# Two attentions with loops of their own, and projected tiles staged unrounded in SBUF

**Trace summary.** The page is one execution under the profiler, slowest core; times in us unless marked ns, Lnnn a source line. Parts: engine busy times, 40 slices in busy tenths (PEclk is TensorE's granted clock), DMA queues, the critical chain, the costliest instruction groups (busy, mean ns, idle before and its releaser), DMA issues. The chain is left out here.

```text
span 1805.2 us, 25992 instructions
## 1 busy us (share of the span) xinstructions
PE 1543.5 (86%) x8898; PEld 1163.3 (64%) x8898; DVE 1039.5 (58%) x2284; ACT 642.7 (36%) x1528; POOL 437.4 (24%) x575
## 2 busy tenths in 40 slices
PE   6899989999995699738986787972999999999995
PEld 4677767777764487625654465651777777777773
DVE  2354544555564365526674767756766666666657
ACT  3344444444442211114553455544322222222212
POOL 1353443444443154315553000100000000000004
PEclk9999999999985799856676798986999999999997
DMA  4101101100000756232222520103221212222207
GB/s 163 36 1 60 60 3 60 60 26 35 25 25 29 248 169 184 91 100 52 60 71 82 198 47 24 24 24 118 92 70 65 67 63 67 67 69 69 70 13 187
DMA packets 74333, 134.06 MB, mean 74 GB/s; under 512 B 8662, under 2 KB 47592, under 8 KB 73448
## 3 DMA queue, kind: packets, MB, share of 16 engines
q1 hardware_dynamic: 72488, 124.16, 21.0%
q0 software_dynamic: 1728, 8.39, 2.4%
HBM read 94.78 MB, written 33.55 MB: 71 GB/s over the span
## 5 line engine op out<-in xcount | busy, mean ns | idle before, releaser
L1767 PE MATMUL ffn_GU<-x2h,ffn_hi 128*128 128x512 f32 x704 | 277.7, 394 | 3.4 <-issue 3.4
L1767 PE MATMUL ffn_GU<-x2l,ffn_hi 128*128 128x512 f32 x704 | 275.1, 391 | 0.0
L314 POOL TENSOR_TENSOR sa_probs<-sa_probs,sa_inverse 128x128 f32<-128x128 f32 (+3 forms) x256 | 179.2, 723 | 280.6 <-DVE sa_inverse L284 280.6
L249 ACT ACTIVATE sa_probs<-sa_S,sa_shift 128x128 f32<-128x128 f32 (+3 forms) x256 | 132.9, 524 | 197.9 <-DVE sa_shift L277 192.6
L236 DVE COPY sa_probs_t<-sa_T 128x128 f32<-128x128 f32 (+2 forms) x192 | 88.4, 487 | 182.2 <-PE sa_T L196 182.1
L475 PE MATMUL sa_projected<-xh,wh 128*128 128x512 f32 x384 | 162.4, 423 | 35.4 <-DVE xl L583 12.2
L1783 PE MATMUL Y<-ffn_hi,ffn_hh 128*128 128x512 f32 x352 | 144.3, 410 | 11.5 <-DVE ffn_raw L1997 3.9
L1876 ACT ACTIVATE ffn_gate<-ffn_GU,ffn_scales 128x512 f32<-128x512 f32 x44 | 30.4, 690 | 345.9 <-PE ffn_GU L1767 345.9
L1767 PEld LDWEIGHTS ffn_GU<-x2h,ffn_hi 128*128 128x128 f32 x704 | 132.7, 188 | 31.7 <-issue 3.6
L475 PE MATMUL sa_projected<-xh,wl 128*128 128x512 f32 x384 | 152.9, 398 | 0.0
L475 PE MATMUL sa_projected<-xl,wh 128*128 128x512 f32 x384 | 152.6, 397 | 0.0
(11 more groups left out here) (240 smaller groups left out, 3039.8 us busy)
## 6 DMA issues: line engine op xcount, KB each, us to landing
ffn_raw<-in_ffn SPq DMA_DIRECT2D x66, 512.0 KB, 3.7
wraw<-in_wqkv SPq DMA_DIRECT2D x24, 512.5 KB, 4.8
scratch_o_hi<-oh SPq DMA_DIRECT2D x8, 512.0 KB, 2.6
scratch_o_lo<-ol SPq DMA_DIRECT2D x8, 512.0 KB, 3.0
woraw<-in_wo SPq DMA_DIRECT2D x8, 512.0 KB, 4.9
oh_t<-scratch_o_hi SPq DMA_DIRECT2D x8, 512.0 KB, 4.7
ol_t<-scratch_o_lo SPq DMA_DIRECT2D x8, 512.0 KB, 6.0
x_t<-in_x SPq DMA_DIRECT2D x8, 512.0 KB, 6.4
```

Of the source, the lines that this page charges most:

```text
L249: act.activation(A.probs[:, s % RING, j, 0:n], A.S[:, j, 0:n], ACT.Exp, bias=A.shift[:, s % RING, j:j + 1], scale=-1.0, accum_out=A.sums[: ...
L314: last = pool.tensor_tensor(p, p, A.inverse[:, u % RING, j:j + 1].broadcast_to((P, n)), ALU.mult)
L1767: last = pe.matmul(bank, w[s][m][:, c * P:(c + 1) * P], x[:, c, at], start=(n == 0), stop=(n == len(terms) - 1))
```

**Timings so far.**

| what | us |
|---|---|
| median of 3 runs | 1804.22 |
| profiled execution, own time | 1806.94 |
| profiled execution, span | 1805.2 |
| TensorE matmuls busy | 1543.5 (86%) |
| VectorE busy | 1039.5 (58%) |
| ScalarE busy | 642.7 (36%) |
| GpSimd busy | 437.4 (24%) |

**Computes.**

```python
def _L0_attn_ref(x, Wq, bq, Wk, bk, Wv, bv, Wo, bo):
    q = (x @ Wq.T + bq).reshape(b, l, h, hd).transpose(0, 2, 1, 3)     # k and v alike
    scores = jnp.einsum('bhqd,bhkd->bhqk', q, k) / math.sqrt(hd)
    scores = jnp.where(causal, scores, -jnp.inf)
    att = jax.nn.softmax(scores, axis=-1)
    out = jnp.einsum('bhqk,bhkd->bhqd', att, v)
    return out.transpose(0, 2, 1, 3).reshape(b, l, d) @ Wo.T + bo

def attention(qkv_in, qkv_w, pos):      # 16 heads of 16, q and k turned by rope
    scores = jnp.einsum('bqhd,bkhd->bhqk', q, k) / np.sqrt(HD)
    scores = jnp.where(mask, scores, -1e30)
    return jnp.einsum('bhqk,bkhd->bqhd', jax.nn.softmax(scores, axis=-1), v)
```

**Modification.** The shared attention functions are split in two sets. In the self-attention (fused) the scores of all four heads of a unit are made in one run, and the projection has 15 steps, the third product in three pieces. ScalarE writes each projected tile with its bias to the SBUF buffer vt as float32, and copies q and k from there to the upper part; VectorE subtracts that from the same buffer, not from PSUM. In the cross-attention the probabilities stay unnormalised: GpSimd makes the inverse sums of a unit and spreads each over 32 columns, TensorE turns them, ScalarE copies them to SBUF, and VectorE multiplies the unit's output by them in place of ScalarE's copy of it. The matching edits of ScalarE's and VectorE's cross loops, of waits and of buffer names are left out.

```diff
+def cross_buffers(sb, ps, sem, tag):
+    A = attention_buffers(sb, ps, sem, tag)
+    A.spread = sb(f"{tag}_spread", [P, RING, H4, 32], F32)
+    A.inverse_t = sb(f"{tag}_inverse_t", [P, RING, P], F32)
+    A.ON = [ps(f"{tag}_ON{r}", [P, 2, P], F32) for r in range(2)]
+    A.spread_ready = sem(f"{tag}_spread_ready")
+    A.inverse_turned = sem(f"{tag}_inverse_turned")
+    A.inverse_lifted = sem(f"{tag}_inverse_lifted")
+    A.normed = sem(f"{tag}_normed")
...
+def score_products(pe, A, Q, g, u, heads):
+    b, qb = u // QB, u % QB
+    n, q0 = (qb + 1) * P, b * SEQ + qb * P
+    for term, (q, k) in enumerate(Q.terms):
+        for j in heads:
+            if term == 0:
+                since(pe, A.exp_done, g, H4 * UNITS, H4 * (u - 1) + j + 1)
+            at = 32 * j
+            last = pe.matmul(A.S[:, j, 0:n], q[at:at + 32, q0:q0 + P],
+                             k[at:at + 32, b * SEQ:b * SEQ + n], start=(term == 0),
+                             stop=(term == len(Q.terms) - 1), skip_group_check=True)
+    last.then_inc(A.scores_ready, 1)
...
+def fused_tensor(pe, A, Q, before, C, g, ended=False, beside=nothing, inputs_ready=nothing, values_ready=nothing):
+    for s in range(PV_LAG if ended else UNITS):
+        late = None if ended and s >= T_LAG else behind(g, s, T_LAG)
+        if not ended:
+            inputs_ready(g, s)
+            score_products(pe, A, Q, g, s, range(H4))
+        for pair in range(2):
+            beside(2 * s + pair)
+            if late:
+                gt, u = late
+                pe.wait_ge(A.probs_ready, gt * 2 * UNITS + 2 * u + pair + 1)
+                turn_pair(pe, A, C, gt, u, pair)
+            if pair == 0 and (at := behind(g, s, PV_LAG)):
+                values_ready(*at)
+                go, u = at
+                since(pe, A.out_hi, go, UNITS, u)
+                since(pe, A.out_lo, go, UNITS, u)
+                value_products(pe, A, A.O[:, 0:P], go, u, Q.v if s >= PV_LAG else before.v)
...
+                since(act, A.turned, g, H4 * UNITS, H4 * (s - RING) + 2 * pair + 2)
+                exponentials(act, A, g, s, PAIRS[pair])
+            if pair == 1 and (at := behind(g, s, PV_LAG)):
+                (go, u), ro = at, r if s >= PV_LAG else 1 - r
+                act.wait_ge(A.pv_done, go * UNITS + u + 1)
+                if u == 0:
+                    out_free(go, ro)
+                act.copy(out_hi[ro][:, u * P:(u + 1) * P], A.O[:, 0:P]).then_inc(A.out_hi, 1)
...
+        heads = slice(2 * pair, 2 * pair + 2)
+        dve.wait_ge(A.exp_done, g * H4 * UNITS + H4 * s + 2 * pair + 2)
+        dve.reciprocal(A.inverse[:, s % RING, heads], A.sums[:, s % RING, heads]).then_inc(A.inverse_ready, 1)
+    for s in range(PV_LAG if ended else UNITS):
+        late = None if ended and s >= T_LAG else behind(g, s, T_LAG)
+        if not ended:
+            dve.wait_ge(A.scores_ready, g * UNITS + s + 1)
+            extrema(dve, A, C, s, range(H4), scale)
+        beside(2 * s)
+        if late:
+            for j in (0, 1):
+                lift(dve.tensor_copy, A, *late, j, dve)
+        if not ended:
+            inverses(s, 0)
+        if at := behind(g, s, PV_LAG):
+            (go, u), ro = at, r if s >= PV_LAG else 1 - r
+            dve.wait_ge(A.out_hi, go * UNITS + u + 1)
+            if u == 0:
+                out_free(go, ro)
+            where = slice(u * P, (u + 1) * P)
+            dve.tensor_tensor(out_lo[ro][:, where], A.O[:, 0:P], out_hi[ro][:, where].bitcast(F32),
+                              ALU.subtract).then_inc(A.out_lo, 1)
+        if not ended:
+            inverses(s, 1)
+        if late:
+            lift(dve.tensor_copy, A, *late, 2, dve)
+        beside(2 * s + 1)
...
+def cross_tensor(pe, A, Q, before, C, g, ended=False):
     for s in range(PV_LAG if ended else UNITS):
         late = None if ended and s >= T_LAG else behind(g, s, T_LAG)
         for pair in range(2):
             if not ended:
+                score_products(pe, A, Q, g, s, PAIRS[pair])
+            at = behind(g, s, PV_LAG) if pair == 0 else None
+            if at:
+                go, u = at
+                since(pe, A.normed, go, UNITS, u - RING + 1)
+                pe.wait_ge(A.spread_ready, go * UNITS + u + 1)
+                pe.transpose(A.ON[u % RING][:, 1, :], A.spread[:, u % RING].rearrange("p h n -> p (h n)"),
+                             C.ident[:, :]).then_inc(A.inverse_turned, 1)
             if late:
+                gt, u = late
+                pe.wait_ge(A.exp_done, gt * H4 * UNITS + H4 * u + 2 * pair + 2)
+                turn_pair(pe, A, C, gt, u, pair)
+            if at:
+                go, u = at
+                pe.wait_ge(A.inverse_lifted, go * UNITS + u + 1)
+                value_products(pe, A, A.ON[u % RING][:, 0, :], go, u, Q.v if s >= PV_LAG else before.v)
...
+def cross_scalar(act, A, g, ended=False):
     for s in range(PV_LAG if ended else UNITS):
+        if at := behind(g, s, PV_LAG):
+            go, u = at
+            since(act, A.normed, go, UNITS, u - RING + 1)
+            act.wait_ge(A.inverse_turned, go * UNITS + u + 1)
+            act.copy(A.inverse_t[:, u % RING, :], A.ON[u % RING][:, 1, :]).then_inc(A.inverse_lifted, 1)
         if not ended:
...
+        if at := behind(g, s, PV_LAG):
+            (go, u), ro = at, r if s >= PV_LAG else 1 - r
+            dve.wait_ge(A.pv_done, go * UNITS + u + 1)
+            dve.wait_ge(A.inverse_lifted, go * UNITS + u + 1)
+            if u == 0:
+                out_free(go, ro)
+            dve.tensor_tensor(out[ro][:, u * P:(u + 1) * P], A.ON[u % RING][:, 0, :], A.inverse_t[:, u % RING, :],
+                              ALU.mult).then_inc(A.normed, 1)
+def cross_spread(pool, A, C, g, u):
+    pool.wait_ge(A.exp_done, g * H4 * UNITS + H4 * u + H4)
+    pool.tensor_tensor(A.inverse[:, u % RING, :], A.sums[:, u % RING, :], C.minus_one[:, :],
+                       ALU.pow).then_inc(A.inverse_ready, 1)
+    since(pool, A.inverse_turned, g, UNITS, u - RING + 1)
+    pool.wait_ge(A.inverse_ready, g * UNITS + u + 1)
+    each = A.inverse[:, u % RING, :].unsqueeze(2).broadcast_to((P, H4, 32))
+    pool.tensor_tensor(A.spread[:, u % RING, :, :], each, C.one[:, :, :], ALU.mult).then_inc(A.spread_ready, 1)
...
+PIECES = (2, 2, 3, 2, 2, 2)
...
+        def staged(m, half):
+            at = half if m == 2 else m
+            return vt[:, at * SEQ:(at + 1) * SEQ]
...
-                        pe.wait_ge(proj_hi, 6 * p + n)
-                    lo = 2 * (n // 3) + max(n % 3 - 1, 0)
-                    if lo or not isinstance(p, int) or p:
-                        pe.wait_ge(proj_lo, 4 * p + lo)
+                        pe.wait_ge(proj_out, 6 * p + n)
...
+                        lower_read = (-1, 0, 0, 2, 1, 0)[n]
+                        if n != 5 and (lower_read > 0 or not isinstance(p, int) or p):
+                            act.wait_ge(proj_lo, 4 * p + lower_read)
                         act.wait_ge(proj_ready, 6 * p + n + 1)
-                        act.activation(dst[:, at], bank[:, :], ACT.Identity,
-                                       bias=bias[:, m:m + 1]).then_inc(proj_hi, 1)
+                        act.activation(to, bank[:, :], ACT.Identity, bias=bias[:, m:m + 1]).then_inc(proj_out, 1)
+                        if m < 2:
+                            act.wait_ge(proj_out, 6 * p + n + 1)
+                            act.copy((sets[r].qh, sets[r].kh)[m][:, at], to).then_inc(proj_hi, 1)
...
-                        dve.wait_ge(proj_hi, 6 * p + n + 1)
-                        dve.scalar_tensor_tensor(lo[:, at], bank[:, :], bias[:, m:m + 1], hi[:, at].bitcast(F32),
-                                                 ALU.add, ALU.subtract).then_inc(proj_lo, 1)
+                        dve.wait_ge(proj_hi, 4 * p + 2 * half + n % 3)
+                        dve.tensor_tensor(lo[:, at], staged(m, half), hi[:, at].bitcast(F32),
+                                          ALU.subtract).then_inc(proj_lo, 1)
```

More of the change, by code:

```diff
@@ L158, in over_groups @@
         group(g, g % 2)
[L161 to L226, removed]
@@ new lines, in turn_pair, with value_products @@
+def turn_pair(pe, A, C, g, u, pair):
+    for j in (2 * pair, 2 * pair + 1):
+        if j >= 2:
+            since(pe, A.lifted_v, g, LIFTS_V, 3 * u + j - 1)
+        elif j == 0:
+            since(pe, A.lifted_v, g, LIFTS_V, 3 * u)
+        else:
+            since(pe, A.lifted_s, g, LIFTS_S, u)
+        for kc in range(u % QB + 1):
+            last = pe.transpose(A.T[:, j % 2, kc, :], A.probs[:, u % RING, j, kc * P:(kc + 1) * P], C.ident[:, :])
+        last.then_inc(A.turned, 1)
+def value_products(pe, A, out, g, u, v):
+    b, qb = u // QB, u % QB
+    since(pe, A.lifted_v, g, LIFTS_V, 3 * u + 3)
+    since(pe, A.lifted_s, g, LIFTS_S, u + 1)
+    for kc in range(qb + 1):
+        for j in range(H4):
+            at = 32 * j
+            last = pe.matmul(out[at:at + 32, :], v[:, b * QB + kc, at:at + 32], A.probs_t[:, u % RING, j, kc, :],
```

(100 more changed lines are left out.)

84 lines of the change are left out of this document (38 added, 46 removed).

**Effect.** Run time went down by 3.5%.

The changed kernel takes 1744.3 us (median of four; 1741.07 to 1748.65) where the kernel before took 1806.13 us in the same series of runs. The ratio is 0.9654, 95% interval 0.9623 to 0.9686: about 62 us faster. The profiled execution took 1748.65 us, its span is 1746.9 us, and the mean granted clock rose from 0.893 to 0.911.

What follows compares the result with a forecast made beforehand. TensorE was taken to set the pace where the change acts. Self-attention 12 + 6 + 7 - 5 = 20 us plus cross-attention 10 us gave 30 us: 1804 - 30 = 1774 us, range 1750 to 1797.

Steps and rivals of the forecast that it cites:

- the clock of 0.68: Cross-attention: TensorE was taken as busy 147 of 172 us at a mean clock of 0.68.
- the added transpose of the inverses: Cross-attention: one more transpose per unit, 32 at 0.12 us, doubled for the switch, a cost of 8 us.
- the vanished wait for GpSimd's multiplication: Cross-attention: transposes no longer wait, 20.4 us at the weight load; after the transposes' cost, 10 us of gain kept.
- with the low clock TensorE itself is nearly the limit: Cross-attention: the reason given for keeping only 10 us of what remained after the added transposes.
- one change of matmul kind less per unit: Self-attention: four heads' scores in one run save 12 us, half of 25.5 us idle for issue at score weight loads.
- The third product in three pieces: Self-attention: half a product beside each group's last unit, 1 us for each of seven groups, 7 us gained.
- a poorer stretch: Self-attention: TensorE busy 64.3 of 70 us at clock 0.95, against 68.0 before it; blamed on units without projection.
- The bank that is freed early: Self-attention: no wait for VectorE's subtraction, 3.9 us in the rows, about 6 us with the prologue's four products.
- The last group: Self-attention: without projection, at clock 0.50, it loses its overlap of head pairs, a charge of 5 us.

**Why the prediction was right in direction and wrong in size.**

Forecast were 30 us, 20 in the self-attention and 10 in the cross-attention. Measured were 62 us by the medians; by the two traces it is 58.3 us, 30.9 in the self-attention and 25.5 in the cross-attention. The direction was right. The time lay below the range, and most steps behind the sum were wrong. In short, the causes are these. In the cross-attention TensorE's mean clock rose from 0.68 to 0.93. In the self-attention the scores of four heads run side by side, which takes 4.9 us off TensorE's busy time in a group at full clock (62.4 to 57.5 us), and the third piece of the projection and the bank that is freed early keep this from turning into waits.

**The main cause of the cross-attention's gain is TensorE's clock, and that step was missing.** The prediction took the clock of 0.68 as given: it charged the added transpose of the inverses as 8 us of cost and put the gain down to the vanished wait for GpSimd's multiplication. The runs show the reverse. With the multiplication alone left out of the kernel before, nothing changed (ratio 0.9995), and the weight loads' wait of 20.4 us for it became one of 15.1 us for the exponentials. With VectorE's reciprocal left out too, the cross-attention went from 153.5 to 149.3 us at clock 0.70. With one more transpose per unit on top, which does nothing useful, it went to 133.4 us, and the clock stood at 1.00 from 18 us after its first scores until 6 us before its last ones. Two idle matmuls for each pair of heads, with all waits kept, also lifted the clock (to 0.89) and cut the cross-attention to 141.8 us.

So the transposes that were priced as a cost carry a large part of the gain. By the traces of this pair of runs it is 15.9 of 25.5 us, against 4.2 us for the two vanished stops, that of TensorE for the multiplication and that of VectorE for its reciprocal, at the low clock. By the medians of the whole kernel the stops are worth 11 us (ratio 0.9938) and the transposes another 11 us (0.9876), with several us of uncertainty each; which is the larger stays open. Both runs with added work for TensorE also had one output bank in place of two. The changed kernel has two and holds the full clock from 20 us after its first scores on, so the single bank is not needed for it; the transposes were not taken away from the changed kernel itself. The 5.4 us between 133.4 and its own 128.0 us were not explained.

One sentence of the prediction did hold: that with the low clock TensorE itself is nearly the limit. It fits that leaving waits out changed little. It should have led to the question of what holds the clock down. The trace of before had a sign of it in sight: its clock fell to 0.5 at least twice in each group, while after the first 20 us of the cross-attention's scores TensorE never stood still for more than 1 us. "TensorE: Matmul & The Clock Gate" of the Trainium skill, in its section "A second HAM failure mode: psum-queue depth-cycling", tells of such a case in another kernel: short idle moments between groups of matmuls let the clock swing between its two levels, and throughput suffers. The trace of before agrees, with 10.3 us idle of the 120 us from 850 to 970 us and a mean clock of 0.70 there. The runs add that one small matmul more per unit, in the kernel without the two stops, was enough to end it.

**Self-attention, the run of four heads.** The prediction counted one change of matmul kind less per unit, 12 us by half of the 25.5 us for which weight loads of scores stood idle for issue. That row did fall as counted, to 13.8 us in 58 places:

```profile
PEld sa_S L189 <- issue: 13.8, 58, 4.0
```

But it is a row of the weight load, and all of TensorE's matmuls together stood idle only 2.0 to 2.3 us in a steady group of before. The mechanism that took TensorE's time down was not seen: four heads in a row occupy TensorE for 0.90 us at 512 keys, as two heads do. With the old order put back alone TensorE's busy time in a group is 62.4 us, as before; with four heads in a row, whichever way they are issued, it is 57.5 us at full clock. That is 4.9 us a group, but only 10.5 us in all reached the end. TensorE stands idle 2.7 to 3.0 us in a steady group, against 0.6 to 0.8 us in the old order, three groups ran at clock 0.97, and the last group became longer. "TensorEngine Tiling (Array Packing)" of the Trainium skill says under "Key Properties" that different tiles of the array can load weights and multiply in parallel; the timeline agrees, with 0.90 us for six and for twelve matmuls.

**The third product in three pieces** was sized at 7 us, as a tidy-up of a poorer stretch. With two pieces put back alone the self-attention ended 21.6 us later, since the last unit then leaves TensorE waiting up to 3.9 us and its clock falls once per group. The stretch that the prediction took its size from, 3.7 us less busy than the one ahead of it, was something else: one idle time of 3.72 us in the third group of eight, for which the profile shows no releaser, and after it 6.8 us at half clock.

```profile
255.44 0.58 PE L179 MATMUL sa_S<-kh,qh 32*128 32x128 f32 x2 [3.72 <-issue]
```

The changed kernel has the same idle time in the same group with three pieces (3.74 us) and with two (3.71 us); in the old order with three pieces it is 2.33 us. In the other steady groups of before the unit without a projection cost no clock: they ran at 1.00. It became costly only in the new order.

**The bank that is freed early** was sized at 6 us, from 3.9 us of waits for VectorE's subtraction and about 2 us in the prologue. With the bank held for the subtraction again in the changed kernel, the self-attention ended 37.5 us later (576.4 against 538.9), 10.2 of them before the first output copy, and TensorE stood idle 6.6 to 7.1 us in a steady group. The wait as it was in the old order did not tell what it would be in the new one. The 37.5 us are more than the early freeing is worth, since one ScalarE copy that before did not have stands in the held chain; how much of them is the copy's was not measured.

**The last group** was charged 5 us for the lost overlap of its pairs of heads. From its first to its last output copy it took 34.7 us, where before it took 37.5. But with the old order put back alone it took 31.2 us, at a clock of 0.89 in place of 0.66. So the run of four heads does cost this group some 3.5 us (one execution each), and the charge was right in sign and near in size; what shortened the group in spite of it was not tested.

So the terms were added as if each stood alone, and they do not. Undone one by one, the order costs 10.5 us, the pieces 21.6 and the early bank 37.5 (with its longer chain), which is 69.6 us of a gain of 31. With two pieces or with the bank held TensorE's busy time stays low (59.9 and 57.3 us in the fifth group), but its idle time there grows from 3.0 to 5.1 and 7.1 us. With the old order the idle time is small (0.8 us), but the busy time is back at 62.4 us.

**What to carry to other kernels.**

Where TensorE is busy and its granted clock is below 1 on average, ask first what would hold the clock up; taking waits of other engines away may do nothing, as it did here (ratio 0.9995), and a small extra matmul per unit may pay more than it costs (133.4 against 149.3 us). Price adjacency: here matmuls of 32 rows in different row groups overlapped while nothing else stood between them, and not where a projection step did, so the order of a loop changed TensorE's busy time (57.5 against 62.4 us). And a wait measured in one order of work says little on the same wait in another; changes that shorten the work and changes that cover the gaps should be sized together.

**What the runs showed of the hardware.**

- The kernel before with 128 idle 128x256 matmuls more in its cross-attention was faster by 1.1% (ratio 0.9888, 0.9854 to 0.9922), with a mean clock of 0.89 against 0.68 there. It also had one output bank in place of two.
- In the kernel without multiplication and reciprocal, one added 128x128 transpose in each unit of some 4 us took the stretch from 850 to 900 us from clock 0.66 to 1.00, again with one output bank in place of two. The changed cross-attention is near such an edge itself: the same code held the full clock after its first 20 us in three traces and fell to half once more, for 10 us, in two others.
- Two runs of matmuls on different row groups overlap fully even when the code issues all of the first run ahead of the second: 0.91 us for both, where one run alone takes 0.90 us.
